# Reordering a query stretch and the routing behind it in a two-layer attention and expert kernel

## The edit

- The sum after the first expert layer is made in halves, and the moments of the first half are taken between them. VectorE normalises the first half; the second is scaled and shifted on ScalarE. Each half is turned by itself, the second one after the third query unit.
- The rotation has four buffer pairs instead of two. GpSimd rotates in the order shift(0), unit 13, shift(1), units 14 and 15.
- Scores of tiles 0 to 2 stand between the last queries and values; the values of tiles 6 and 7 use banks 6 and 7. The first tile is normalised before the last query unit is read.
- A matmul with a constant matrix gives the mean over features of the routing weights, which is taken off them. The raw rows are turned and multiplied by these centred weights, and the logits are multiplied by the reciprocal deviation when they are read; the normalised copy of each row goes.
- Routing runs in four groups (4, 2, 1 and 1 tiles) instead of three (4, 3, 1), with the ranks ahead of the output projection in the last round of the loop, and the last output projection split around the ranks of tile 6.
- The casts of the sorting constants stand before the expert outputs are added.

```diff
-        rc = [r3[:, n:n + 1024].rearrange("p (o n) -> p o n", o=2) for n in (6144, 4096)]
-        rs = [r3[:, n:n + 1024].rearrange("p (o n) -> p o n", o=2) for n in (7168, 5120)]
+        turning = ((r3, 6144), (r3, 4096), (r2, 8192), (r2, 10240))
+        rc = [w[:, n:n + 1024].rearrange("p (o n) -> p o n", o=2) for w, n in turning]
+        rs = [w[:, n + 1024:n + 2048].rearrange("p (o n) -> p o n", o=2) for w, n in turning]
...
+        wr = small[:, 16:24]
+        xp_rstd = wk[:, 0:(NT - 1) * XW].rearrange("p (t d) -> p t d", t=NT - 1)[:, :, RSTD]
...
-            return (6, 4, 2, 0, 6, 4, 6, 4)[unit - 2 * HG]
+            return (6, 4, 2, 0, 6, 4, 4, 6)[unit - 2 * HG]
+        def turning_of(unit):
+            return unit % 4 if unit >= 2 * HG - 1 else 0
...
-            return 2 if t == 6 else 0
+            return 6 if t >= 6 else 0
...
             shift(0)
+            rotate(3 * HG + 1, to_queries)
+            shift(1)
             rotate(3 * HG + 2, to_queries)
-            shift(1)
             rotate(3 * HG + 3, to_queries)
             for t in range(NT):
...
             scatter(0, 0, 4)
+            scatter(1, 4, 2)
             row_inverse_root(NT - 1)
-            scatter(1, 4, 3)
-            scatter(2, 7, 1)
+            scatter(2, 6, 1)
+            scatter(3, 7, 1)
...
-            copy_norm(1)
+            act.wait_ge(xnT_made, 3)
+            nc.scalar.copy(xnT[:, 0:512], ps[:, 4]).then_inc(xnT_ready, 1)
+            act.wait_ge(shiftn_ready, 3)
+            scale_and_shift(1).then_inc(xn_ready, 1)
+            act.wait_ge(xnT_made, 4)
+            nc.scalar.copy(xnT[:, 512:1024], ps[:, 5]).then_inc(xnT_ready, 1)
...
-                if t >= 2:
-                    copy_row_norm(t - 2)
+                if 2 <= t < NT - 1:
+                    copy_turned_rows(t - 2)
+                if t >= NT - 2:
+                    copy_turned_rows(t - 1)
                 act.wait_ge(o1T_made, t + 1)
                 for u in range(2):
                     nc.scalar.copy(o1T[:, :, 64 * u:64 * u + 64], ps[:, 6 + u].rearrange("p (c m) -> p c m", m=64)).then_inc(o1T_ready, 1)
-                if t == NT - 1:
-                    copy_row_norm(NT - 2)
-                    copy_residual(NT - 1)
-                    copy_row_norm(NT - 1)
+            copy_residual(NT - 1)
+            copy_turned_rows(NT - 1)
...
-                if unit >= 2 * HG:
-                    dve.wait_ge(rot_done, unit - 1)
+                r = turning_of(unit)
+                if unit >= 2 * HG + 3:
+                    dve.wait_ge(rot_done, unit - 3)
+                elif unit >= 2 * HG - 1:
+                    dve.wait_ge(rot_done, 2 * HG - 1)
                 elif unit >= 1:
                     dve.wait_ge(rot_done, unit)
...
-            link(nc.vector.tensor_tensor(x[:].rearrange("p (a j d) -> p j a d", a=2, j=4),
-                                         x[:].rearrange("p (a j d) -> p j a d", a=2, j=4),
-                                         ps[:, 4:8, 0:256].rearrange("p j (a d) -> p j a d", a=2), ALU.add))
-            moments(0)
+            for h in range(2):
+                new = x[:, 512 * h:512 * h + 512].rearrange("p (j d) -> p j d", j=4)
+                link(nc.vector.tensor_tensor(new, new, ps[:, 4:8, D * h:D * h + D], ALU.add))
+                if h == 0:
+                    moments(0)
+            nc.vector.scalar_tensor_tensor(wr, ps[:, 4, 2 * D:2 * D + E1], -CD / D, cols[:, COL_WR:COL_WR + E1], ALU.mult, ALU.add).then_inc(wr_ready, 1)
+            apply_norm(0).then_inc(xn_ready, 1)
             moments(1)
-            apply_norm(0).then_inc(xn_ready, 1)
-            apply_norm(1).then_inc(xn_ready, 1)
-            dve.wait_ge(sort_in, 16)
-            nc.vector.tensor_copy(tri[:], rows[:, SORT_TRI:SORT_TRI + P]).then_inc(tri_ready, 1)
-            nc.vector.memset(ones[:], 1.0).then_inc(tri_ready, 1)
-            nc.vector.tensor_copy(base[:], rows[:, SORT_BASE:SORTS]).then_inc(tri_ready, 1)
+            rotary(2 * HG - 1)
+            fold_mean(1)
...
-            def row_norm(t):
-                dve.wait_ge(xr_rstd, t + 1)
-                if t >= 2:
-                    dve.wait_ge(xrT_made, t - 1)
-                nc.vector.tensor_scalar(xr[:, t % 2], xp[t][:, 0:D], xp[t][:, MEAN:MEAN + 1], xp[t][:, RSTD:RSTD + 1], ALU.subtract, ALU.mult).then_inc(xr_ready, 1)
             def route(n, t, tiles=1):
+                dve.wait_ge(xr_rstd, t + tiles)
                 dve.wait_ge(route_ready, n + 1)
                 bank, c = logits_at(t)
-                nc.vector.tensor_tensor(rl[:, t:t + tiles], ps[:, bank, c:c + tiles * E1].rearrange("p (t e) -> p t e", e=E1),
-                                        over(rows[:, ROW_BR:ROW_BR + E1], tiles), ALU.add).then_inc(route_read, 1)
-                dve.wait_ge(route_read, n + 1)
+                if tiles == 1:
+                    link(nc.vector.scalar_tensor_tensor(rl[:, t], ps[:, bank, c:c + E1], xp[t][:, RSTD:RSTD + 1], rows[:, ROW_BR:ROW_BR + E1], ALU.mult, ALU.add))
+                else:
+                    link(nc.vector.tensor_tensor(rl[:, t:t + tiles], ps[:, bank, c:c + tiles * E1].rearrange("p (t e) -> p t e", e=E1),
+                                                 each(xp_rstd[:, t:t + tiles], E1), ALU.mult))
+                    link(nc.vector.tensor_tensor(rl[:, t:t + tiles], rl[:, t:t + tiles], over(rows[:, ROW_BR:ROW_BR + E1], tiles), ALU.add))
...
-            for unit in range(2 * HG - 1, 3 * HG + 2):
+            for unit in range(2 * HG, 3 * HG + 2):
                 rotary(unit)
             dve.wait_ge(mask_in, 16)
             mask_and_max(0)
             rotary(3 * HG + 2)
             mask_and_max(1)
+            normalise(0)
             rotary(3 * HG + 3)
-            normalise(0)
             for t in range(NT):
                 if t + 2 < NT:
                     mask_and_max(t + 2)
-                if t >= 2:
-                    row_norm(t - 2)
                 if t + 1 < NT:
                     normalise(t + 1)
                 if t >= 1:
                     row_moments(t - 1)
-                if t == NT - 1:
-                    find_slots(0, 0, 4)
                 if t == NT - 2:
                     route(0, 0, 4)
                     pick(0, 4)
-            row_norm(NT - 2)
-            route(1, 4, 3)
-            pick(4, 3)
+                if t == NT - 1:
+                    find_slots(0, 0, 4)
+                    route(1, 4, 2)
+                    pick(4, 2)
+            find_slots(1, 4, 2)
+            route(2, 6)
+            pick(6, 1)
+            find_slots(2, 6, 1)
             row_moments(NT - 1)
-            find_slots(1, 4, 3)
-            row_norm(NT - 1)
-            route(2, NT - 1)
+            route(3, NT - 1)
             pick(NT - 1, 1)
-            find_slots(2, NT - 1, 1)
-            bank, c = rank_at(2)
+            find_slots(3, NT - 1, 1)
+            bank, c = rank_at(3)
...
-                elif t >= 6:
-                    pe.wait_ge(proj_read, 2 * HG + t - 3)
+                elif t == 6:
+                    pe.wait_ge(proj_read, 3 * HG + 1)
+                elif t == 7:
+                    pe.wait_ge(v1_ready, 7)
...
+            for u in range(2):
+                ins = mm(ps[64 * u:64 * u + 64, 4, 2 * D:2 * D + E1], share[:], cols[:, COL_WR:COL_WR + E1], start=True, stop=True)
             ins.then_inc(ffn0_ready, 1)
...
-            def turn_row_norm(t):
-                pe.wait_ge(xr_ready, t + 1)
+            def turn_rows(t):
+                pe.wait_ge(att1_read, t + 1)
                 if t < 4:
                     pe.wait_ge(o1T_ready, 2 * (t + 2))
-                elif t == 4:
+                elif t < 6:
                     pe.wait_ge(s1_read, NT)
                 else:
-                    pe.wait_ge(xrT_ready, t)
-                tr(xrT_at(t), xr[:, t % 2], ident).then_inc(xrT_made, 1)
+                    pe.wait_ge(xrT_ready, t if t == 7 else 5)
+                tr(xrT_at(t), xp[t][:, 0:D], ident).then_inc(xrT_made, 1)
             def logits(t):
                 pe.wait_ge(xrT_ready, t + 1)
                 bank, c = logits_at(t)
-                return mm(ps[:, bank, c:c + E1], xrT[:, t], cols[:, COL_WR:COL_WR + E1], start=True, stop=True)
+                return mm(ps[:, bank, c:c + E1], xrT[:, t], wr, start=True, stop=True)
...
-            def project_out(t):
+            def project_chunks(a, b):
+                for c in range(a, b):
+                    ins = mm(ps[:, 6, 0:D], o1T[:, c], wo[:, c * D:c * D + D], start=False, stop=(c == 7))
+                return ins
+            def begin_project(t):
                 pe.wait_ge(o1T_ready, 2 * t + 1)
                 mm(ps[:, 6, 0:D], ident, x3[:, t], start=True, stop=False)
                 pe.wait_ge(o1T_ready, 2 * t + 2)
-                for c in range(8):
-                    ins = mm(ps[:, 6, 0:D], o1T[:, c], wo[:, c * D:c * D + D], start=False, stop=(c == 7))
-                ins.then_inc(att1_ready, 1)
```

(117 more changed lines are left out.)

## The computation

```python
x = x + _L0_ffn_ref(_layernorm(x), ...)                      # 32 experts, each mixes its 8 best tokens
# second cross-attention: 16 heads of 64, window of 32
qh, kh = rope(layernorm(x) @ wq.T), rope(ctx @ wk.T);  vh = ctx @ wv.T
scores = where((j <= i) & (j >= i - 32), einsum(qh, kh) * 64 ** -0.5, -1e30)
x = x + (softmax(scores) @ vh) @ wo.T
# second expert layer: 8 experts, one for each token
xf = layernorm(x)
expert_idx = argmax(xf @ Wr.T + br)
x = x + (relu(xf @ W1[e].T + b1[e]) @ W2[e].T + b2[e])       # e = expert_idx of the token
```

## Where the time went without the edit

| | before |
|---|---|
| median of 3 runs | 232.58 us (229.22 to 237.35) |
| profiled execution | 232.4 us, span 230.6 us |
| TensorE busy | 173.5 us (75%) |
| VectorE busy | 155.8 us (68%) |
| ScalarE busy | 94.1 us (41%) |
| GpSimd busy | 91.6 us (40%) |
| chain that ended last | TensorE 60%, VectorE 15%, ScalarE 9%, issue 9% |

### One profiled run, no edit

The page is one execution under the profiler, slowest core; times in us unless marked ns, Lnnn a source line. Parts: engine busy times, 40 slices in busy tenths (PEclk is TensorE's granted clock), DMA queues, the critical chain, the costliest instruction groups (busy, mean ns, idle before and its releaser), DMA issues.

```text
span 230.6 us, 7641 instructions
## 1 busy us (share of the span) xinstructions
PE 173.5 (75%) x3175; PEld 125.1 (54%) x3175; DVE 155.8 (68%) x345; ACT 94.1 (41%) x170; POOL 91.6 (40%) x88
## 2 busy tenths in 40 slices
PE   0088598499998678998717988987895208999990
PEld 0074443235454434444416987976884206899990
DVE  2879798716556197897999887988643343577860
ACT  2562023354223312105114765757872022577740
POOL 2500434304325133799773343144027610055554
PEclk9999899769999997999976999999999655599997
DMA  6808299999999960000000000019801112220000
GB/s 238 339 6 324 67 375 425 418 426 416 416 329 211 158 116 0 0 0 3 4 4 3 6 3 6 3 31 369 338 3 38 47 29 66 54 69 24 23 18 7
DMA packets 12289, 31.19 MB, mean 135 GB/s; under 512 B 1360, under 2 KB 8530, under 8 KB 9952
## 3 DMA queue, kind: packets, MB, share of 16 engines
q1 hardware_dynamic: 11376, 29.54, 37.9%
q0 software_dynamic: 736, 1.07, 1.5%
q10 hardware_dynamic: 144, 0.11, 0.2%
HBM read 27.17 MB, written 4.00 MB: 135 GB/s over the span
## 4 chain that ended last, share of the span: by engine, by line
PE 60%; DVE 15%; ACT 9%; issue 9%; POOL 3%; DMA 2%; POOLq 1%; SPq 0%; DVEq 0%
PE ps L839 10%; PE ps L1148 7%; PE ps L1156 6%; PE ps L1016 5%; PE ps L832 4%; PE ps L1040 4%; PE ps L1076 4%; PE ps L937 3%; ACT r L490 3%; PE ps L954 3%; PE ps L1026 3%; DMA x<-in_x 2%; DVE r L584 2%; PE ps L947 1%; DVE stats L559 1%
## 5 line engine op out<-in xcount | busy, mean ns | idle before, releaser
L338 POOL TENSOR_TENSOR r<-r 128x512 f32<-128x512 f32 x16 | 20.3, 1272 | 48.9 <-DVE r L584 48.9
L583 DVE TENSOR_TENSOR r<-ps,con 128x1024 f32<-128x1024 f32 x16 | 19.5, 1218 | 10.4 <-PE ps L839 7.8
L397 POOL DMA_INDIRECT out<-r,token x15 | 14.7, 979 | 28.1 <-DVE token L805 25.0
L363 POOL TENSOR_TENSOR r<-r,small 128x1024 f32<-128x1024 f32 x8 | 15.3, 1918 | 17.2 <-DVE small L690 17.2
L428 ACT COPY r<-ps 128x1024 f32<-128x1024 f32 x8 | 8.1, 1012 | 33.2 <-PE ps L832 33.2
L490 ACT COPY r<-ps 64x512 f32<-64x512 f32 x32 | 18.5, 578 | 5.5 <-PE ps L1026 5.0
L339 POOL TENSOR_TENSOR r<-r 128x512 f32<-128x512 f32 x16 | 20.6, 1289 | 0.0
L1148 PE MATMUL ps<-r 128*128 128x128 f32 x120 | 18.9, 308 | 1.3 <-ACT r L522 1.3
L584 DVE TENSOR_TENSOR r<-ps,con 128x1024 f32<-128x1024 f32 x16 | 19.4, 1212 | 0.0
L1016 PE MATMUL ps<-r 32*64 32x64 f32 x1024 | 14.1, 241 | 6.5 <-issue 3.9
L1148 PEld LDWEIGHTS ps<-r 128*128 128x128 f32 x120 | 17.2, 221 | 2.4 <-ACT r L522 2.4
(11 more groups left out here) (168 smaller groups left out, 337.2 us busy)
## 6 DMA issues: line engine op xcount, KB each, us to landing
r<-in_w SPq DMA_DIRECT2D x16, 1024.0 KB, 8.6
r<-in_fw SPq DMA_DIRECT2D x2, 2048.0 KB, 10.5
sorted_x<-rows SPq DMA_DIRECT2D x1, 2423.5 KB, 22.5
r<-sorted_x SPq DMA_DIRECT2D x15, 65.5 KB, 1.8
x<-in_x SPq DMA_DIRECT2D x1, 512.0 KB, 3.8
cx<-in_ctx SPq DMA_DIRECT2D x1, 512.0 KB, 5.4
cxT<-in_ctxT SPq DMA_DIRECT2D x1, 512.0 KB, 6.2
wk<-in_wk SPq DMA_DIRECT2D x1, 512.0 KB, 6.8
```

The source lines that it names most:

```text
L338: nc.gpsimd.tensor_tensor(dst(n, 2 * c), rc[r][:, 0], rs[r][:, 1], ALU.subtract)
L363: nc.gpsimd.tensor_tensor(sm[:, t % 3], sm[:, t % 3], each(mx1[:, t % 2], S), ALU.subtract).then_inc(s1_shifted, 1)
L583: nc.vector.tensor_tensor(rc[r].rearrange("p o (b s) -> p (o b) s", s=S), src, over(cos, 16), ALU.mult)
```

## Expected

VectorE was taken to bound the kernel between 88 and 122 us. The terms gave 232.6 - 4.3 - 0.5 + 0.7 + 0.9 = 229.4 us, set at 229.2 because the profiled loop may pull in a little more; range 225.5 to 232.8.

## Measured

The edit cost 5.2% of the run time.

The changed kernel takes 244.67 us (median of 10 runs, 242.14 to 248.93) against 232.4 us of the kernel before (10 runs, 229.22 to 237.35): ratio 1.0519, 95% interval 1.0447 to 1.0591. It is slower by about 5%, where 229.2 us was forecast. Single executions of a kernel can be a few per cent slower than the rest at a lower granted clock: the ratios here leave such ones out, the medians do not, and the profiled execution of the changed kernel (246.87 us, clock 0.871) is one of them. So its stages are read against those of the kernel before only where they differ by much more than that.

A forecast was written before the change was run, and what follows sets the result against it.

The forecast's parts named there:

- The query stretch gains 4.3 us.: Between 88 and 122 us: the mask that began at 121.52 would begin near 117.2, a gain of 4.3 us.
- the 1.2 us counted for half of the norm: Ahead of the query projections: VectorE would be rid of half of the 2.36 us norm at 84.99.
- 2 us of VectorE's idle time: Between 88 and 122 us: four rotation buffers and earlier scores would regain 2 of VectorE's 4.7 us idle.
- The half norm lets the first query unit's rotation begin at 89.1 instead of 91.44.: Start of the queries: the first projection would begin before the norm's second half exists, a gain of 2.3 us.
- The tail loses 0.7 us, because the last root stands behind six scatters.: End of the loop: last logits read at about 181.8 instead of 181.11, their root behind six scatters instead of four.
- The loop gives 0.5 us and loses 0.9.: Attention loop: one small VectorE operation less per tile gains 0.5 us; first ranks ahead of the seventh output projection lose 0.9.
- The other side: Slower case: GpSimd's 26.31 us bounds the query stretch, no gain there, tail loses 1.6 us: about 234 us; no separate chance.

## Review

### Why the prediction was wrong

**The main cause: a wait for a transfer, moved forward with three casts.** 229.2 us were forecast and 244.67 measured. The change also moved three small VectorE instructions, two casts and a memset of sorting constants, from behind the normalisation to a place ahead of the bias additions of the expert outputs, on which the sum into x and so the whole query stretch depend. The prediction has no term for this move: it put its cost at nothing, without a reason, and took the start of the query stretch as given. The first cast waits for the transfer of the constants. The queue of SyncE issued it only at 80.06 us, behind a mask transfer whose issue held the queue for 14.18 us, and it landed 7.0 us later. VectorE works its instructions in order, so it stood idle for 9.82 us with ready work behind the wait:

```profile
65.85 14.18 SPq L299 DMA_DIRECT2D r<-in_mask  x1
80.06 0.45 SPq L300 DMA_DIRECT2D rows<-in_sort  x1
```

```profile
87.13 0.23 DVE L684 CAST tri<-rows 128x128 bf16<-128x128 f32 x1 [9.82 <-DMA rows<-in_sort]
```

That this is the cause was shown both ways. With these three instructions alone put back the changed kernel took 235.37 us instead of 244.67, 9.3 us less; with them alone moved forward the kernel before took 240.1 us instead of 232.5, 7.6 us more. In the kernel before the data had landed at about 85.7 and the cast came at 87.27: a place that looks late was the right one. The Trainium skill, "TensorE: Matmul & The Clock Gate", section "Architectural detail: the array is 16× 32×32, not 1× 128×128", calls VectorE's queue a strict FIFO; the trace agrees, as the additions followed the casts at 87.44, with no earlier start.

**"The query stretch gains 4.3 us."** Wrong, and also apart from the casts: with them put back, 2.9 us of the medians are still lost (235.37 against 232.51), and since the routing part of the change alone cost nothing (ratio 1.0001, 0.9966 to 1.0035), the reordered stretch must have lost most of them, by elimination. In the profile with the casts put back, the stretch from the sum into x to the mask of the third tile took 41.97 us, against 40.57 before. Busy time of the engines in that stretch, before and with the casts put back (start:end, length, TensorE, weight loads, VectorE, ScalarE, GpSimd, clock):

```profile
80.95:121.52 40.57, 30.61 (x444) 15.40 (x444) 35.53 (x55) 8.62 (x9) 28.36 (x23) 0.92 0.10 17
```

```profile
82.71:124.68 41.97, 32.23 (x452) 15.92 (x452) 34.66 (x54) 10.92 (x15) 25.79 (x21) 0.98 0.08 13
```

VectorE had 0.87 us less to do, near the 1.2 us counted for half of the norm. But its idle time rose from 5.04 to 7.31 us, where 2 us less had been forecast. The failed step is that the prediction counted 2 us of VectorE's idle time as waiting for GpSimd's buffers and for the order of the scores. Of the 4.7 us in which VectorE idled between 88 and 122 us before, one wait of 0.41 us was for GpSimd; four waits, 4.1 us in all, were for TensorE, two of them (1.95 us) for scores:

```profile
101.71 1.23 DVE L583 TENSOR_TENSOR r<-ps,con 128x1024 f32<-128x1024 f32 x1 [0.41 <-POOL r L339]
```

So two more buffer pairs could give back 0.4 us, and the waits for the first scores came to 1.76 us with the casts put back, 0.2 us less. The units still needed TensorE, and TensorE a free PSUM bank and the copies of ScalarE. Two new waits, of 2.06 and 2.81 us, made the loss, and both were followed up.

The first was shown. The second half of the norm, now on ScalarE, held the copy of the values of tile 5 back to 97.97, so that their bank came free at 98.98, TensorE began unit 11 (the fourth query unit) only then, and VectorE waited 2.06 us for it. ScalarE, then TensorE, with the casts put back:

```profile
97.97 1.02 ACT L441 COPY r<-ps 128x1024 f32<-128x1024 f32 x1
```

```profile
99.04 5.42 PE L859 MATMUL ps<-xnT,wq 128*128 128x512 f32 x12 [1.59 <-ACT r L441]
```

With the casts put back and that copy put ahead of the copy of the turned half, the wait was 0.21 us, the stretch 39.71 us and the kernel 234.09 us, level with the kernel before (ratio 1.0019, 0.9976 to 1.0063).

The second is the normalisation of the first tile, now ahead of the last query unit: with the casts put back it waited for the exponents, which stood behind the last values on ScalarE:

```profile
119.73 1.22 DVE L715 TENSOR_REDUCE small<-r 128x16 f32<-128x1024 f32 x1 [2.81 <-ACT r L498]
```

With the casts put back and the exponents ahead of those values that wait went, and 2.10 us came for the last unit; the kernel took 236.58 us and gained nothing. About 1.2 us of the new wait is a lower clock of TensorE in that profile (the last values took 3.15 instead of 1.98 us), so how much the order alone would give is not shown. Even with the copy put first, then, the stretch gave 0.9 us in one profile, not 4.3.

**"The half norm lets the first query unit's rotation begin at 89.1 instead of 91.44."** It was a gain of 2.3 us counted from the sum into x. With the casts put back it began 9.43 us after that sum (92.14 - 82.71), before 10.49 us: 1.06 us gained. The last of the three instructions, now behind the last key unit, held VectorE for 1.04 us of it. The gain was then lost at unit 11.

**"The tail loses 0.7 us, because the last root stands behind six scatters."** The step was right and did not matter. With the casts put back the logits were read 9.75 us after the root of the seventh tile, before 9.05: 0.70 us lost, as said. But from there to the first block position it took 4.92 us instead of 5.64, so the stage broke even (14.67 and 14.69 us). With the change's routing part alone, and the same six scatters ahead of the root, it took 14.67 us as well. The last ranks were read 0.63 us after TensorE began them, before 1.42; why is not settled.

**"The loop gives 0.5 us and loses 0.9."** From the third mask to the root of the seventh tile: 50.54 us before, 50.92 with the casts put back, a loss of 0.38 us. That this is near the sum is luck as far as the runs go: five kernels with the same instructions there took 50.92 to 52.90 us, and neither term was measured by itself.

**The other side.** The strongest way to a slower kernel was named as GpSimd's rotations, at 234 us. GpSimd's busy time in the stretch fell from 28.36 to 25.79 us, and the only wait of VectorE for it there was one of 0.34 us; the kernel became slower by another way, which had no place in the chances (0.09 for slower).

What stays open is how the remaining 2.9 us with the casts put back divide. In that profile 1.76 us of the lag were there at the sum into x already, 1.04 of them at the last but one key unit, ahead of all that the change touches; 1.40 came in the query stretch. But TensorE's clock was 0.98 in that stretch, and 0.92 before. In the kernel that also had the last tile's root ahead of two scatters, which changes only instructions far behind, the same stretch took 43.69 us at a clock of 0.92, 3.1 us more than before at the same clock. Two profiles at different clocks do not tell how much is the order and how much the clock.

### What to carry to other kernels

An instruction that waits for a transfer costs nothing only as long as the data lands before the engine comes to it. Before such an instruction is moved forward, even one of 0.2 us, set the landing time (issue plus landing) beside the time at which the engine would arrive, and look at what is queued behind it on that engine and ahead of it on the DMA queue.

Idle time of a bounding engine is no gain in hand. Read first what each wait is for: here 0.4 of 4.7 us were for the engine whose buffers were doubled. Then, for every wait that is to go, name the next condition (bank, copy on another engine, order of TensorE) and its time. Taking work off a busy engine helps only if the engine that gets it had nothing urgent next in line.

### What the runs showed of the hardware

- Issuing one mask transfer of 128 KB held the queue of SyncE for 13.94 us before and 14.18 us after, in a stretch in which the page shows the DMA engines over 90% busy; the 139 KB behind it could not be issued until then, though it landed within 7.5 us once it was. The time is that of the issue and not of a wait for TensorE: the mask waits for the fourth group of expert outputs, whose matmuls ended at 65.78, and its issue began at 65.85.
- The wait lowered TensorE's clock as well. It fell to the lower level, 0.50 (1.2 GHz), after TensorE had run out of work at 80.5 us, and the stretch from 84 to 96 us was granted 0.50, where the kernel with the casts put back had 0.97 (and, from 80 to 84, a short low stretch of its own, 0.66). With the casts alone moved forward in the kernel before, it was 0.50 from 84 to 92 us too. So the 9.3 and 7.6 us that the wait cost hold the slower TensorE behind it; the runs do not part the two. The changed kernel, then the one with the casts put back:

```profile
84.00:96.00 12.00, 6.83 (x45) 3.61 (x46) 5.02 (x21) 0.59 (x1) 1.02 (x1) 0.50 0.11 24
```

```profile
84.00:96.00 12.00, 10.98 (x27) 4.44 (x25) 11.49 (x32) 3.15 (x6) 6.11 (x7) 0.97 0.11 23
```

- The cast of 128x32 took 0.12 us in the changed kernel, with GpSimd idle, and 1.12 us at 91.10 with the casts put back, while GpSimd was rotating (its operation ran from 90.91 to 92.18). All four kernels that have the cast at that place show 1.12 us, the four others 0.12. Small VectorE work beside a busy GpSimd can be several times dearer than its row elsewhere says:

```profile
90.91 1.27 POOL L345 TENSOR_TENSOR r<-r 128x512 f32<-128x512 f32 x1 [1.25 <-DVE r L604]
```
